# Graph attention, eight batches: GpSimd's division behind the normalisations, ScalarE's elu passes behind exponential and marks, with other data layouts and start and end orders

**Trace summary.** How to read it: one execution, slowest core, us unless ns; L and a number is a source line. 1 busy time by engine, 2 the same in 40 slices (tenths; PEclk the granted TensorE clock), 3 DMA queues, 4 the chain that set the end, 5 groups by cost and what they waited for, 6 DMA issues and landing times.

```text
span 169.8 us, 3364 instructions
## 1 busy us (share of the span) xinstructions
PE 154.5 (91%) x1329; PEld 152.4 (90%) x1329; DVE 141.0 (83%) x255; ACT 109.1 (64%) x161; POOL 65.0 (38%) x59
## 2 busy tenths in 40 slices
PE   5965996999999999999999999999999999999820
PEld 5865996999999999999999999999999999898820
DVE  0746689799998999899989998999989448995880
ACT  3183998856974698486876588459749875040560
POOL 2530421404345263608171625435454026134351
PEclk9997899999999999999999999999999999999995
DMA  5999999999993999089935996399604000400421
GB/s 141 335 420 428 369 409 387 404 421 365 413 425 140 321 423 415 41 241 423 419 156 145 388 426 284 88 321 426 282 6 118 4 0 2 124 6 0 139 66 54
DMA packets 21972, 42.33 MB, mean 249 GB/s; under 512 B 1089, under 2 KB 17729, under 8 KB 17985
## 3 DMA queue, kind: packets, MB, share of 16 engines
q1 hardware_dynamic: 21520, 41.95, 66.4%
q10 hardware_dynamic: 432, 0.13, 0.4%
HBM read 37.88 MB, written 4.19 MB: 248 GB/s over the span
## 4 chain that ended last, share of the span: by engine, by line
PE 67%; DVE 14%; DMA 10%; SPq 3%; POOL 2%; issue 2%; POOLq 0%; DVEq 0%
PE acc L635 53%; DMA xs<-in_x 10%; DVE weights L455 7%; PE prep L612 6%; PE g_row L630 4%; PE prep L601 3%; SPq L182 1%; POOL res L251 1%; DVE y L531 1%; DVE num L527 1%; DVE ey L537 1%; DVE rden L529 1%; DVE stats L419 1%; DVE num L464 1%; PE prep L616 1%
## 5 line engine op out<-in xcount | busy, mean ns | idle before, releaser
L635 PE MATMUL acc<-v,weights 128*128 128x129 f32 x1024 | 119.1, 275 | 1.4 <-DVE num L527 1.0
L635 PEld LDWEIGHTS acc<-v,weights 128*128 128x128 f32 x1024 | 116.8, 192 | 1.8 <-DVE num L527 1.2
L455 DVE SCALAR_TENSOR_TENSOR weights<-g_row,q_col,edges 128x1024 f32<-128x1024 f32 x64 | 79.2, 1275 | 6.4 <-PE g_row L630 6.4
L327 ACT ACTIVATE edges<-adj_cols 128x2048 bf16<-128x2048 int32 x31 | 58.8, 1908 | 24.5 <-DVE weights L455 24.5
L239 POOL TENSOR_TENSOR v<-wh,b_col 128x1032 f32<-128x1032 f32 (+2 forms) x9 | 15.5, 1723 | 36.4 <-ACT b_col L321 36.4
L429 DVE TENSOR_SCALAR xn<-xs,stats,rstd 128x128 f32<-128x128 f32 x64 | 24.3, 442 | 2.5 <-POOL rstd L234 2.5
L251 POOL TENSOR_TENSOR res<-ey,xs 128x1024 f32<-128x1024 f32 x7 | 16.5, 2360 | 12.8 <-DVE ey L474 12.8
L231 POOL TENSOR_SCALAR var<-stats 128x8 f32<-128x8 f32 (+1 forms) x9 | 1.8, 202 | 38.5 <-DVE stats L419 38.5
L419 DVE BATCH_NORM_STATS2 stats<-xs 128x6 f32<-128x256 f32 x32 | 11.3, 416 | 6.0 <-DMA xs<-in_x 6.0
L245 POOL TENSOR_TENSOR y<-num,rden 128x1024 f32<-128x1024 f32 x7 | 13.3, 1898 | 7.0 <-DVE rden L470 7.0
L612 PE MATMUL prep<-u,hT 128*128 128x130 f32 x128 | 15.8, 276 | 0.1
(11 more groups left out here) (46 smaller groups left out, 72.2 us busy)
## 6 DMA issues: line engine op xcount, KB each, us to landing
adj_cols<-in_adj_turned SPq DMA_DIRECT2D x31, 1024.0 KB, 11.4
xs<-in_x SPq DMA_DIRECT2D x7, 512.0 KB, 7.2
out<-res SPq DMA_DIRECT2D x7, 512.0 KB, 3.6
adj_cols<-in_adj_turned SPq DMA_DIRECT2D x2, 512.0 KB, 7.1
xs<-in_x SPq DMA_DIRECT2D x2, 256.0 KB, 3.8
out<-xn SPq DMA_DIRECT2D x8, 64.0 KB, 1.7
w_rows<-in_w ACTq DMA_DIRECT2D x1, 64.0 KB, 2.6
u<-in_w_turned ACTq DMA_DIRECT2D x1, 64.0 KB, 6.1
```

Of the source, the lines that this page charges most:

```text
L327: nc.scalar.activation(edges[:, 2 * c:2 * c + 2], adj_cols[:, slot], ACT.Relu, scale=LARGE).then_inc(edges_ready, 1)
L455: nc.vector.scalar_tensor_tensor(weights[:, jt], g_row[:, :], q_col[:, n % 2, jt:jt + 1], edges[:, jt], ALU.max, ALU.min).then_inc(weighte ...
L635: return nc.tensor.matmul(bank_of(i), weights[:, jt, i * P:(i + 1) * P], v[:, n % 2, jt], start=jt == 0 and i % 3 == 0, stop=jt == TILES - ...
```

**Starting point.**

- median of 3 executions: 171.13 us (171.03 to 171.24)
- profiled execution, its own time: 171.6 us
- its span in the profile: 169.8 us
- TensorE busy: 154.5 us, 91% of the span
- VectorE busy: 141.0 us, 83%
- ScalarE busy: 109.1 us, 64%
- GpSimd busy: 65.0 us, 38%
- mean granted TensorE clock: 0.975 of full speed

**Reference program.**

```python
h = jnp.maximum(_layernorm(x, axis=-1), 0.0)
Wh = jnp.einsum('bni,oi->bno', h, W)
si, sj = Wh @ a[0, :128], Wh @ a[0, 128:]
e = leaky_relu(si[:, :, None] + sj[:, None, :], negative_slope=0.2)
attention = softmax(where(adj > 0, e, -9e15), axis=-1)
out = x + elu(einsum('bij,bjo->bio', attention, Wh))
```

**Change tried.**

- GpSimd's division of a batch also waits until VectorE has normalised all rows of the batch three further on (which happens in the same loop pass). VectorE does both halves of that normalisation, then the score maxima, before source tile 5.
- ScalarE's two elu passes stand behind the exponential of the shifted scores and the marking of chunk 2, not ahead of them.
- The scaled variance is taken on VectorE instead of GpSimd, with the factor sqrt(D) in the drain's scale.
- x, out and the parameters have other layouts in memory: a partition's eight rows of x lie together, and W, a and W's transpose are one tensor with one load.
- The drain of the sum row has its own place and count, behind the factors in the first batch; the work of the first two batches is ordered differently on TensorE, ScalarE and VectorE.
- In the last batch ScalarE's passes and the sum with x use the memory of `hT` and `xn`, and the averages no longer wait for the previous batch's residual.

```diff
-    x_t = x.rearrange("b (t p) d -> b p t d", p=P)
-    out_t = out.rearrange("b (t p) d -> b p t d", p=P)
...
-        last = xn
+        last, last_e = xn, hT
...
-                sp.dma_start(tiles(xs[:, n]), x_t[n]).then_inc(x_loaded[n], 16)
+                sp.dma_start(tiles(xs[:, n]), x[n]).then_inc(x_loaded[n], 16)
...
+            sp.dma_start(tiles(xs[:, 0, 0:HN]), x[0, :, 0:HT]).then_inc(x_head_loaded, 16)
+            sp.dma_start(tiles(xs[:, 0, HN:N]), x[0, :, HT:TILES]).then_inc(x_loaded[0], 16)
+            sp.dma_start(w_all[:, :], params).then_inc(w_loaded, 16)
...
-            def reciprocal_deviation(n, t0, t1, count):
-                pool.wait_ge(stats_ready, count)
-                nc.gpsimd.tensor_scalar(var[:, t0:t1], stats[:, n % 2, t0:t1, 2], 1.0 / D, EPS, ALU.mult, ALU.add
-                                        ).then_inc(var_ready, 1)
+            def reciprocal_deviation(t0, t1, count):
                 pool.wait_ge(var_ready, count)
...
             def divide(n):
                 pool.wait_ge(rden_ready, n + 1)
+                if n + 3 < BATCHES:
+                    pool.wait_ge(xn_ready, 2 * (n + 4))
                 nc.gpsimd.tensor_tensor(tiles(y[:, :]), num[:, :, 0:D], spread(rden[:, :], TILES),
                                         ALU.mult).then_inc(y_ready, 1)
...
             act.wait_ge(adj_head_loaded, 16)
             nc.scalar.activation(edges[:, 0], adj_cols[:, 0, 0], ACT.Relu, scale=LARGE).then_inc(head_marked, 1)
-            prepare(0)
-            for i in range(len(WH_FILLS)):
-                drain_wh(0, i)
+            drain_hT(0, 1)
+            drain_wh(0, 0)
+            widen_hsum(0)
+            drain_wh(0, 1)
+            drain_wh(0, 2)
             exp_factors(0)
-            prepare(1)
+            drain_sum(0)
             exp_shifted(0)
             act.wait_ge(adj_loaded[0], 16)
             nc.scalar.activation(edges[:, 1], adj_cols[:, 0, 1], ACT.Relu, scale=LARGE).then_inc(edges_ready, 1)
+            prepare(1)
             mark_edges(0, 1)
+            mark_edges(0, 2)
             for i in range(len(WH_FILLS)):
                 drain_wh(1, i)
-            for c in range(2, CHUNKS):
-                mark_edges(0, c)
+            drain_sum(1)
+            mark_edges(0, 3)
...
                     exp_factors(n + 1)
+                if n < LAST:
+                    exp_shifted(n + 1)
+                    mark_edges(n + 1, 2)
                 if n > 0:
                     exp_of_negative_part(n - 1)
                 if n < LAST:
-                    exp_shifted(n + 1)
-                    mark_edges(n + 1, 2)
                     mark_edges(n + 1, 3)
...
                     normalise(n + 2, 0)
-                edge_weights(n, 5)
+                    normalise(n + 2, 1)
                 if n < LAST:
                     score_maxima(n + 1)
-                if n + 2 < BATCHES:
-                    normalise(n + 2, 1)
+                edge_weights(n, 5)
                 if n < LAST:
                     score_shift(n + 1)
...
             dve.wait_ge(y_ready, LAST)
-            dve.wait_ge(res_ready, LAST)
             for k, i in enumerate(LAST_ORDER):
                 average(k, i)
...
-            fill_hT(1, 0)
-            fill_hT(1, 1)
             fill_m(0)
             fill_g(0)
-            for i in range(len(WH_FILLS)):
-                fill_wh(1, i)
             for n in range(LAST):
-                if n > 0:
-                    fill_hT(n + 1, 0)
-                    fill_hT(n + 1, 1)
+                fill_hT(n + 1, 0)
+                fill_hT(n + 1, 1)
                 sum_source(n, 0)
                 sum_source(n, 1)
-                if n > 0:
-                    for i in range(len(WH_FILLS)):
-                        fill_wh(n + 1, i)
+                for i in range(len(WH_FILLS)):
+                    fill_wh(n + 1, i)
```

More of the change, by code:

```diff
@@ L1 @@
+import math
 import concourse.bass as bass
@@ L10, with graph_attention_kernel @@
 AX = mybir.AxisListType
[L13 to L16, removed]
+def graph_attention_kernel(nc, x, adj, adj_turned, params, out):
+    BATCHES, P, TILES, D = x.shape
+    N = TILES * P
     HT = TILES // 2
@@ L29, in graph_attention_kernel @@
     NO_EDGE = -9e15
+    ROOT_D = math.sqrt(D)
     WH_FILLS = ((0, 3), (3, 6), (6, 8))
@@ L79, in graph_attention_kernel @@
         ones = sb("ones", [P, P])
-        w_rows = sb("w_rows", [P, D])
-        a_cols = sb("a_cols", [P, 2])
-        u = sb("u", [P, UW])
+        w_all = sb("w_all", [P, D + UW])
+        w_rows, a_cols, u = w_all[:, 0:D], w_all[:, D:D + 2], w_all[:, D:D + UW]
         sjmax = sb("sjmax", [P, 1])
@@ L97, in graph_attention_kernel @@
         x_head_loaded = sem("x_head_loaded")
-        w_loaded, w_turned_loaded, a_loaded = sem("w_loaded"), sem("w_turned_loaded"), sem("a_loaded")
+        w_loaded = sem("w_loaded")
         adj_loaded = sems("adj_loaded", 2 * CHUNKS)
@@ L101, in graph_attention_kernel @@
         prep_filled, drained, hsum_ready = sem("prep_filled"), sem("drained"), sem("hsum_ready")
-        m_filled = sem("m_filled")
+        m_filled, wh_ready = sem("m_filled"), sem("wh_ready")
         sjmax_ready, m_ready = sem("sjmax_ready"), sem("m_ready")
@@ L185, in store @@
                 sp.wait_ge(res_ready, n + 1)
-                sp.dma_start(out_t[n], tiles(res[:, :])).then_inc(stored, 16)
-            sp.dma_start(tiles(xs[:, 0, 0:HN]), x_t[0, :, 0:HT]).then_inc(x_head_loaded, 16)
-            sp.dma_start(tiles(xs[:, 0, HN:N]), x_t[0, :, HT:TILES]).then_inc(x_loaded[0], 16)
+                sp.dma_start(out[n], tiles(res[:, :])).then_inc(stored, 16)
+            sp.dma_start(tiles(xs[:, 0, 0:HN]), x[0, :, 0:HT]).then_inc(x_head_loaded, 16)
+            sp.dma_start(tiles(xs[:, 0, HN:N]), x[0, :, HT:TILES]).then_inc(x_loaded[0], 16)
+            sp.dma_start(w_all[:, :], params).then_inc(w_loaded, 16)
             sp.dma_start(adj_cols[:, 0, 0:1], adj_turned[0, :, 0:1]).then_inc(adj_head_loaded, 16)
@@ L209, in _ @@
                 sp.wait_ge(last_res, k + 1)
-                sp.dma_start(out_t[LAST, :, i], last[:, cols]).then_inc(last_stored[i], 16)
+                sp.dma_start(out[LAST, :, i], last[:, cols]).then_inc(last_stored[i], 16)
             def general_tile(n, r, t):
@@ L215, in general_tile @@
                 sp.wait_ge(gen_res_ready, r + 1)
-                sp.dma_start(out_t[bass.ds(n, 1), :, t:t + 1, :].rearrange("o p t d -> p (o t d)"), gen_res
+                sp.dma_start(out[bass.ds(n, 1), :, t:t + 1, :].rearrange("o p t d -> p (o t d)"), gen_res
                              ).then_inc(gen_stored, 16)
@@ L261, in _ @@
             pool.wait_ge(consts_ready, CONSTANTS)
-            reciprocal_deviation(0, 0, HT, 1)
-            reciprocal_deviation(0, HT, TILES, 2)
-            reciprocal_deviation(1, 0, TILES, 3)
+            reciprocal_deviation(0, HT, 1)
+            reciprocal_deviation(HT, TILES, 2)
+            reciprocal_deviation(0, TILES, 3)
             scale_rows(0, 0, 2)
@@ L268, in _ @@
                 if n + 2 < BATCHES:
-                    reciprocal_deviation(n + 2, 0, TILES, n + 4)
+                    reciprocal_deviation(0, TILES, n + 4)
                 if n > 0:
@@ L278, in _ @@
                 pool.wait_ge(last_elu, k + 1)
-                nc.gpsimd.tensor_tensor(last[:, cols], ey[:, cols], x_of(LAST, i, i + 1), ALU.add).then_inc(last_res, 1)
+                nc.gpsimd.tensor_tensor(last[:, cols], last_e[:, cols], x_of(LAST, i, i + 1), ALU.add).then_inc(last_res, 1)
             def general_batch(n):
@@ L290, in drain_hT @@
                 act.wait_ge(prep_filled, FILLS * n + half + 1)
-                nc.scalar.activation(hT[:, half * HN:(half + 1) * HN], prep[half][:, :], ACT.Relu,
+                nc.scalar.activation(hT[:, half * HN:(half + 1) * HN], prep[half][:, :], ACT.Relu, scale=ROOT_D,
                                      accum_out=hsum[:, half:half + 1]).then_inc(drained, 1)
@@ L306, in drain_wh, with drain_sum @@
                 done = nc.scalar.activation(wh[:, n % 2, t0:t1, 0:UW], src, ACT.Copy)
[L307 to L311, removed]
+                done.then_inc(drained if t1 < TILES else wh_ready, 1)
+            def drain_sum(n):
+                t0, t1 = WH_FILLS[-1]
+                o = (t1 - t0) * UW + 2
+                wait(act, num_copied, len(BANKS) * (n - 1))
+                nc.scalar.activation(tiny_row[:, n % 2, 0:D], prep[(1 + len(WH_FILLS)) % 3][:, o:o + D], ACT.Copy, scale=TINY
+                                     ).then_inc(drained, 1)
             def exp_factors(n):
-                act.wait_ge(drained, DRAINS * (n + 1))
+                act.wait_ge(wh_ready, n + 1)
                 nc.scalar.activation(g_col[:, :], wh[:, n % 2, :, 0], ACT.Exp, scale=FACTOR)
@@ L339, in prepare @@
                 widen_hsum(n)
[L341 to L344, removed]
             act.wait_ge(consts_ready, CONSTANTS)
```

(67 more changed lines are left out.)

**Predicted.** The prediction took TensorE as the steady-state bound, at 18.16 us a batch. Its terms summed as 5.4 - 2.1 - 1.3 = +2.0 us, giving 173.1 us, range 169.5 to 175.0.

**After the run.** Slower: a run takes 2.7% more time than it did.

The changed kernel took 175.66 us (median of 4, 175.44 to 175.94) beside 171.08 us for the kernel before on the same chip: ratio 1.0271, 95% interval 1.0235 to 1.0307. It is slower, by 4.6 us. Its profiled span is 174.2 us against 169.8.

A forecast was written before the change was run, and what follows sets the result against it.

The forecast's parts named there:

- The path through the engines: Mark of chunk 2, then ScalarE's passes, delay VectorE's elu to near 70.1 us and the next weights to near 71.25.
- The stall per boundary: TensorE waits about 0.8 us for the copy of bank 1 at six boundaries: +5.0 us, +0.4 in the last batch.
- The end: Last averages no longer wait for the 2.36 us residual addition; perhaps 0.3 us comes back by overlap: -2.1 us.
- The start: x arrives in longer rows and the first batch's maxima come sooner, but ScalarE's marks still gate the weights: -1.3 us.
- The shorter normalisations: VectorE time saved by normalisations with no division beside them only becomes a wait for TensorE's transpose of the maxima.
- The strongest way to the other side: Late elu is absorbed before TensorE needs bank 1; only savings at both ends remain: about 167.7 us; faster given 0.24.

**Why the prediction was right in direction and cause, and wrong in size.**

The main cause of the 4.6 us: ScalarE marks two tiles of edges (1.9 us) ahead of the two elu passes, which VectorE's in-order elu waits for. That delays the next batch's weights and the copies of the accumulators, and TensorE stops at each batch boundary; a batch takes 19.20 us instead of 18.16. With only that mark moved behind the passes, and everything else of the change kept, the kernel took 169.44 us, 0.8% under the kernel before. With only the late passes added to the kernel before, it took 177.39 us.

- **The path through the engines: right.** The prediction followed mark, passes, elu, weights, copy of bank 1 and TensorE's third tile from rows of the kernel before and gave the elu's start as about 70.1 us and the weights' as 71.25. The changed kernel's trace has 70.21 and 71.35. The reason it could do so: each of these engines runs its instructions in the program's order, so where nothing else is awaited a moved instruction starts when what now stands ahead of it ends.
- **The stall per boundary: the stop right, its price undersized.** TensorE was to wait about 0.8 us for the copy of bank 1, which at six boundaries was written as 5.0 us, with 0.4 us more in the last batch: 5.4 us. The stop itself was 0.83 us (TensorE's seventh record was due at 75.18 and started at 76.01). A batch lost 1.04 us all the same. The forecast had nothing for the rest: the first product, which waits for the copy of bank 0 (73.74 to 74.29), started 0.04 us late too, and after each of the two waits TensorE's second record started late, by 0.07 and 0.10 us. With only the elu passes put back ahead of exponential and mark the stop was 0.25 us and the late second record again 0.10: together the 0.35 us that a batch took there above 18.16. Why a row of matmuls starts again slowly is not tested; the trace shows that the weight load, which otherwise starts 0.11 us ahead of its matmul, starts together with it at 76.01. That the stop fits so well is partly luck: the forecast took the first product's start from the chain of waits (74.42), where TensorE's own timeline has 74.25, and the copies came 1.1 us later beside that product, not 1.24. From the transpose of batch 2's maxima to the elu of batch 6 all this adds up to 6.3 us (the transpose came 0.88 us earlier than before, the elu's end 5.39 us later).
- **The end: the step that failed.** Dropping the wait for the residual addition (2.36 us) was to save 2.1 us, 0.3 us being left for the two engines' overlap. By the two traces it saved 0.82 us: from the end of the elu to the last piece of the chain 9.92 us (160.35 to 170.27) instead of 10.74 (154.96 to 165.70). VectorE's first multiplication of the last batch took 1.68 us where the next seven took 0.29, and ended with GpSimd's residual. So the wait was mostly exchanged for a hold inside an instruction. With the wait put back, the end took 0.82 us longer in the trace and that multiplication 0.29 us; the whole kernel took 177.31 us beside 175.66, a difference that the intervals of the two ratios leave open between 0.7 and 3.0 us. (The Trainium skill, SBUF — State Buffer, section "Who interferes with whom", says that VectorE and GpSimd share one port pair under an exclusive lock. The trace agrees: the 0.29 us multiplication did not slow by a factor but ended when the 2.36 us addition did.)
- **The start: a little too hopeful.** 1.3 us were estimated; 0.88 us came. ScalarE's marks were named as the gate, and the chain of the changed kernel shows one there. In two runs with the same start code (one without the division's wait, one with the residual's wait put back) a load of x stands there instead, so this gate is not the only one. How much is due to the longer rows of x and how much to the new order, no run separates.
- **The shorter normalisations: right.** They were said to become a wait of VectorE for the transpose of the maxima. VectorE waits 7.4 us there, in six batches. With the division's wait removed the normalisations grew, the wait shrank to 2.0 us, and the time was 176.46 us, no better.
- **Sum.** 6.3 - 0.9 - 0.8 = 4.6 us to the last piece of the chain, as the medians differ (the two profiled spans differ by 4.4), where the forecast had 5.4 - 1.3 - 2.1 = 2.0. All three terms erred towards too fast, 0.9, 0.4 and 1.3 us, and 175.66 lies above the upper bound of 175.0. The end's term alone, put right, gives 174.4, inside the range.
- **What the prediction did not see: the division's wait is not free once the passes are early.** With only the passes put back ahead of exponential and mark, the kernel took 171.99 us, at 18.51 us a batch: y, the divided result that the passes read, comes late, so the exponential behind the passes is late, so GpSimd's scaling runs beside VectorE's elu, which then takes 2.45 us instead of 1.22. With the division's wait gone as well it took 170.06 us at 18.16 us a batch. With late passes the wait makes no difference that these runs show.

The strongest way to the other side, that the late elu is absorbed before TensorE needs bank 1, did not happen. TensorE went on 0.61 us after the copies of banks 1 and 2 started (75.40 to 76.01). In the kernel before they started at 74.13, and TensorE came to bank 1 at 74.92; an estimate from these rows is 0.2 us to spare, against copies that came 1.1 us later beside TensorE's first product.

**What to carry to other kernels.**

An engine with a third of its time free can still set the pace: price a reorder by the instant at which the next engine in order needs the result, not by busy shares, and walk the chain to the tightest consumer (here a bank copy with about 0.2 us to spare, by the estimate above). Put a long instruction that nobody awaits soon behind the short ones that somebody does; here one mark moved was worth 3.5% (1.0271 against 0.9923). When a wait between VectorE and GpSimd is dropped, look for operations of the two that then overlap and hold each other before counting the wait as saved.

**What was not expected of the hardware.**

- Of VectorE's operations beside a GpSimd operation, some were held and some were not. Held: a 128x128 float32 multiplication in on-chip memory (1.68 us for 0.29) and the elu with two such inputs of 128x1024 (2.45 us for 1.22 beside the scaling, which ended at 69.67). Not held: the attention weights, with one input in the accumulator memory (two in 2.47 us beside the residual at 71.52, and two in 2.47 us at 156.75, with GpSimd idle), and the averages' additions (0.29 us).
- TensorE's pause at a batch boundary cost 0.99 us from the first product to the next group of matmuls where the idle time in its row was 0.66 us: 0.83 us of late start, and 0.07 and 0.10 us behind the two waits.
